# Vision-layer kernel: pixels projected before their norm, attended rows copied inside SBUF, last expert pair split

**Profiler page.** One profiled execution on the slowest core, in us unless ns is written; L12 is line 12 of the kernel. 1 busy time (PEld: TensorE's weight loads), 2 busy tenths in 40 slices (PEclk: granted clock), 3 DMA queues, 4 the chain that ended last, 5 costly groups with the idle time before them and its releaser, 6 DMA issues.

```text
span 93.8 us, 2352 instructions; the slowest of 8 cores (91.9 to 93.8 us)
## 1 busy us (share of the span) xinstructions
PE 83.8 (89%) x707; PEld 66.0 (70%) x707; DVE 57.0 (61%) x147; ACT 41.0 (44%) x102; POOL 38.2 (41%) x81
## 2 busy tenths in 40 slices
PE   3999898989999999979999999999999999999500
PEld 2775556878889878768996699877858767756200
DVE  3142348463753889794578788449774878442840
ACT  3200704482588976756351547761245322413000
POOL 3038034663367647322036543995313072066030
PEclk9999759999999999999999999999999999999996
DMA  0789999998300000000000000000000001000011
GB/s 8 152 159 275 265 271 354 362 334 322 157 9 3 0 7 0 0 0 7 0 0 0 0 7 3 0 0 0 7 0 0 0 7 30 5 3 0 3 49 49
DMA packets 2254, 6.68 MB, mean 71 GB/s; under 512 B 249, under 2 KB 1058, under 8 KB 2114
## 3 DMA queue, kind: packets, MB, share of 16 engines
q1 hardware_dynamic: 2242, 6.53, 24.0%
HBM read 6.22 MB, written 0.31 MB: 70 GB/s over the span
## 4 chain that ended last, share of the span: by engine, by line
PE 81%; DVE 7%; issue 5%; ACT 1%; POOL 1%; POOLq 1%; DVEq 0%; ACTq 0%
PE ps L743 18%; PE ps L630 13%; PE ps L593 11%; PE ps L750 7%; PE ps L691 5%; PE ps L665 5%; PE ps L677 5%; PE ps L651 4%; PE ps L702 3%; PE ps L728 3%; PE ps L725 2%; PE ps L601 2%; PE ps L585 2%; ACT xT L486 1%; PE ps L710 1%
## 5 line engine op out<-in xcount | busy, mean ns | idle before, releaser
L306 POOL TENSOR_TENSOR we_lo<-we,we_hi 128x512 fp32r<-128x512 f32 x8 | 10.0, 1274 | 5.7 <-ACT we_hi L448 5.7
L486 ACT ACTIVATE xT<-ps,cst 128x111 f32<-128x111 f32 (+1 forms) x18 | 6.2, 437 | 12.0 <-PE ps L574 12.0
L593 PE MATMUL ps<-wp,xT 128*111 128x256 f32 (+1 forms) x36 | 10.1, 439 | 1.1 <-ACT xT L486 1.1
L288 POOL TENSOR_SCALAR var_eps<-mv 111x1 f32<-111x1 f32 (+1 forms) x12 | 2.3, 189 | 19.5 <-DVE mv L852 8.2
L593 PEld LDWEIGHTS ps<-wp,xT 128*111 128x111 f32 (+1 forms) x36 | 6.5, 189 | 3.9 <-issue 3.0
L417 ACT ACTIVATE prob<-prob 101x592 f32<-101x592 f32 x8 | 5.6, 698 | 7.3 <-DVE prob L920 7.3
L743 PE MATMUL ps<-we_hi,tT_hi 128*111 128x512 f32 (+1 forms) x24 | 8.6, 440 | 0.1
L630 PE MATMUL ps<-tT,wb 128*128 128x74 f32 (+1 forms) x48 | 8.2, 314 | 0.0
L908 DVE TENSOR_TENSOR vbd<-ps,cst 111x512 f32<-111x512 f32 x8 | 5.4, 688 | 4.0 <-PE ps L651 4.0
L750 PE MATMUL ps<-idle 128*128 128x256 f32 x16 | 6.4, 585 | 1.6 <-DVE idle L1027 1.6
L691 PEld LDWEIGHTS ps<-vbd,pT 111*64 111x64 f32 (+2 forms) x192 | 6.2, 125 | 2.1 <-issue 1.8
(11 more groups left out here) (97 smaller groups left out, 158.9 us busy)
## 6 DMA issues: line engine op xcount, KB each, us to landing
we<-in_we SPq DMA_DIRECT2D x1, 2048.0 KB, 17.0
wp<-in_wp SPq DMA_DIRECT2D x2, 384.0 KB, 7.9
wa<-in_wa SPq DMA_DIRECT2D x1, 768.0 KB, 11.3
wb<-in_wb SPq DMA_DIRECT2D x1, 768.0 KB, 18.0
xt<-in_xt SPq DMA_DIRECT2D x2, 336.0 KB, 8.9
rows<-in_rows SPq DMA_DIRECT2D x1, 336.0 KB, 10.5
wa<-in_wa SPq DMA_DIRECT2D x1, 256.0 KB, 11.7
xt<-in_xt SPq DMA_DIRECT2D x1, 240.0 KB, 3.3
```

Of the source, the lines that this page charges most:

```text
L306: pool.tensor_tensor(we_lo[:, i, cut], we[:, i, cut], we_hi[:, i, cut].bitcast(F32), ALU.subtract).then_inc(welo_made, 1)
L486: act.activation(xT[t][:, f, :], bank(PIXELS[t][half])[:, k * m:(k + 1) * m], ACT.Identity, scale=cst[:, C_G + f:C_G + f + 1], bias=cst[:, ...
L593: last = pe.matmul(bank(EMBED[t])[0:ROWS[t], 0:D], xT[t][:, f, :], wp[:, f, :], start=False, stop=(f == FC - 1))
```

**Old kernel.**

| what | before |
|---|---|
| device time, median of 3 (lowest to highest) | 95.56 us (95.56 to 95.74) |
| profiled execution: device time | 95.35 us |
| profiled execution: span of the slowest core | 93.8 us |
| spans of the 8 cores | 91.9 to 93.8 us |
| mean granted TensorE clock of the cores | 0.973 to 0.996 |
| TensorE (PE) busy over the span | 83.8 us, 89% |
| VectorE (DVE), ScalarE (ACT), GpSimd (POOL) busy | 57.0, 41.0, 38.2 us |
| PE busy from 4 to 14 us, and granted clock there | 9.54 of 10 us, 0.83 |
| PE busy from 60 to 80 us | 19.98 of 20 us |
| PE busy from 80 to 88 us | 7.90 of 8 us |
| share of PE in the chain that ended last | 81% |

**Reference program.**

```python
# tokens: 36 patches of 768 pixels per image, plus one class token
patches = x.reshape(b, C, h, P, w, P).transpose(0, 2, 4, 3, 5, 1).reshape(b, h * w, P * P * C)
z = layernorm(patches, ln1_g, ln1_b)                  # over 768, eps 1e-5
z = einsum('bnp,pe->bne', z, W_proj) + b_proj         # 768 -> 256
z = layernorm(z, ln2_g, ln2_b)
h = concatenate([cls, z], axis=1) + pos_emb           # 37 rows of 256 per image
# attention 1: 16 heads of 16, softmax, output projection
h = layernorm(h + attn(h))
# attention 2 (no output projection) beside 8 experts, of which the top 2 of a gate count
attn_out = softmax(q @ k.T / sqrt(16)) @ v
moe_out = einsum('bsef,bse->bsf', einsum('bsd,edf->bsef', h, W_experts) + b_experts, combine)
out = layernorm(h + attn_out + moe_out)
```

**Patch.** It has five parts. The raw pixels are turned and projected; the first norm is put on afterwards as a product of three rows (minus the mean and the deviation twice, against the projected gain, the projected offset and the bias), and the second norm takes an epsilon scaled by the row's variance. Half of the turned pixels leave PSUM by VectorE. The `attend` product with the 0/1 matrix is gone: SyncE copies the attended rows inside SBUF by DMA, and VectorE adds them. The last expert pair is two products of 256 columns in two banks. The lists of all engines are laid anew, with four short filling products around the first transposes.

```diff
-TILE_PAIRS = (((0, 2),), ((1, 2), (2, 0)), ((2, 3), (3, 1)))
-STEPS = (("tok", "e1", "e3", "side", "att"), ("tok", "e1", "att", "side", "e3"), ("tok", "e1", "att", "side", "e3"))
+TILE_PAIRS = ((0,), (1, 2), (2, 3))
+CUT = 32
+STEPS = (("tok", "off", "e1", "e3", "side", "att"), ("tok", "off", "e1", "att", "side", "e3"), ("tok", "off", "e2", "side", "att", "e3"))
+SIDE = ((0, 2), (0, 2), (0, 1))
 BANK = 512
 IDLE = 256
-WARM = 8
+WARM = 4
...
+            def put_rows(p):
+                sp.wait_ge(o_made, PAIRS + p + 1)
+                for i in range(2):
+                    image = 2 * p + i
+                    t = max(k for k in range(TILES) if IMAGE0[k] <= image)
+                    r0 = S * (image - IMAGE0[t])
+                    for k0, k1 in ((0, CUT), (CUT, S)):
+                        sp.dma_start(arow[r0 + k0:r0 + k1, t, :], osb[AT * i + k0:AT * i + k1, p, :]).then_inc(in_att[t], 16)
+            def store(t):
                 sp.wait_ge(yn_made, t + 1)
                 sp.dma_start(a["out"][t, 0:LOADED[t], :], y[0:LOADED[t], t, :]).then_inc(in_out, 16)
+            put_rows(0)
+            put_rows(1)
+            put_rows(2)
+            store(0)
+            put_rows(3)
+            store(1)
+            store(2)
             sp.wait_ge(in_out, 16 * TILES)
...
+            def deviation(t):
+                m = ROWS[t]
+                pool.wait_ge(mv_made, t + 1)
+                pool.tensor_scalar(var_eps[0:m, 0, t:t + 1], mv[0:m, t, 1:2], EPS, 1.0, ALU.add, ALU.mult).then_inc(eps_added[0], 1)
+                pool.wait_ge(eps_added[0], t + 1)
+                if t == 0:
+                    pool.wait_ge(pack_made, 1)
+                pool.tensor_tensor(pack[0:m, t, EXT + 1:XR], var_eps[0:m, 0, t:t + 1].to_broadcast([m, 2]), half[0:m, :], ALU.pow
+                                   ).then_inc(std_made, 1)
+                pool.tensor_scalar(scaled_eps[0:m, t:t + 1], var_eps[0:m, 0, t:t + 1], EPS, 1.0, ALU.mult, ALU.mult).then_inc(eps2_made, 1)
...
-                for f in range(FC):
-                    half, k = divmod(f, FH)
-                    if k == 0:
-                        act.wait_ge(xT_ps, 2 * t + half + 1)
-                    act.activation(xT[t][:, f, :], bank(PIXELS[t][half])[:, k * m:(k + 1) * m], ACT.Identity,
-                                   scale=cst[:, C_G + f:C_G + f + 1], bias=cst[:, C_OFF + f:C_OFF + f + 1]).then_inc(xT_sb, 1)
+                act.wait_ge(xT_ps, 2 * t + 1)
+                for f in range(FH):
+                    act.activation(xT[t][:, f, 0:m], bank(PIXELS[t][0])[:, f * m:(f + 1) * m], ACT.Copy,
+                                   scale=cst[:, C_G + f:C_G + f + 1]).then_inc(xT_sb, 1)
+            def projected_rows():
+                act.wait_ge(ext_ps, 1)
+                act.activation(gc[0:EXT + 2, :], bank(EMBED[0])[0:EXT + 2, 0:D], ACT.Copy).then_inc(gc_made, 1)
+            def turned_stats(t):
+                m = ROWS[t]
+                act.wait_ge(row_ps, t + 1)
+                act.activation(srow[EXT:XR, t, 0:m], bank(KX)[EXT:XR, 0:m], ACT.Copy).then_inc(row_sb, 1)
...
-                pe.wait_ge(xn_made, t + 1)
+                pe.wait_ge(in_xt[t], 16)
                 if t == 0:
                     pe.wait_ge(in_cst, 16)
-                if t == 2:
-                    pe.wait_ge(xT_sb, FC)
                 for f in range(FC):
                     half, k = divmod(f, FH)
+                    if t == 2 and k == 0:
+                        pe.wait_ge((xT_sb, xR_sb)[half], FH)
                     last = pe.transpose(bank(PIXELS[t][half])[:, k * m:(k + 1) * m], xt[0:m, t, f * P:(f + 1) * P], ident[0:m, 0:m])
                     if k == FH - 1:
                         last.then_inc(xT_ps, 1)
-            def embed_bias(t):
-                m = ROWS[t]
-                if t == 0:
-                    pe.wait_ge(row_made, 1)
+            def keep_warm(k):
+                pe.matmul(bank(TURN)[:, 0:IDLE], idle[:, 0:P], idle[:, :], start=True, stop=True)
+            def embed_first(t):
+                m = XWIDE[t]
+                take(EMBED[t], *((gc_made, 1) if t == 0 else (zc_made, t + 1)))
+                if t == 0:
+                    pe.wait_ge(ext_made, 3)
+                    pe.wait_ge(in_wp[0], 16)
+                for f in range(FH):
+                    pe.wait_ge(xT_sb, FH * t + f + 1)
+                    pe.matmul(bank(EMBED[t])[0:m, 0:D], xT[t][:, f, 0:m], wp[:, f, :], start=(f == 0), stop=False)
+            def embed_rest(t):
+                m = XWIDE[t]
+                if t == 0:
+                    pe.wait_ge(in_wp[1], 16)
+                for f in range(FH, FC):
+                    pe.wait_ge(xR_sb, FH * t + f - FH + 1)
+                    last = pe.matmul(bank(EMBED[t])[0:m, 0:D], xT[t][:, f, 0:m], wp[:, f, :], start=False, stop=(t == 0 and f == FC - 1))
+                if t == 0:
+                    last.then_inc(ext_ps, 1)
+            def turn_stats(t):
+                m = ROWS[t]
+                take(KX, row_sb, t + 1)
+                pe.wait_ge(neg_made, t + 1)
+                pe.wait_ge(std_made, t + 1)
+                pe.transpose(bank(KX)[0:XR, 0:m], pack[0:m, t, :], ident[0:m, 0:m]).then_inc(row_ps, 1)
+            def shift(t):
+                m = ROWS[t]
+                if t == 0:
                     pe.wait_ge(in_bp, 16)
-                take(EMBED[t], zc_made, t + 1)
-                pe.matmul(bank(EMBED[t])[0:m, 0:D], ones[:, 0:m], bp[:, :], start=True, stop=False)
-            def embed(t):
-                for f in range(FC):
-                    if t == 0 and f * WP_PARTS % FC == 0:
-                        pe.wait_ge(in_wp[f * WP_PARTS // FC], 16)
-                    pe.wait_ge(xT_sb, FC * t + f + 1)
-                    last = pe.matmul(bank(EMBED[t])[0:ROWS[t], 0:D], xT[t][:, f, :], wp[:, f, :], start=False, stop=(f == FC - 1))
-                last.then_inc(u_ps, 1)
+                    pe.wait_ge(gc_made, 1)
+                pe.wait_ge(row_sb, t + 1)
+                if t == 0:
+                    take(KX, u_made, 1)
+                pe.matmul(bank(SHIFTED[t])[0:m, 0:D], srow[EXT:XR, t, 0:m], gc[EXT:XR, :], start=(t == 0), stop=True).then_inc(u_ps, 1)
...
-            def attend(t):
+            def offsets(t):
                 m = ROWS[t]
                 pe.wait_ge(in_be, 16)
-                take(KX, acc_made[t], count_through(t, "att"))
+                take(KX, acc_made[t], count_through(t, "off"))
                 pe.wait_ge(cT_sb, t + 1)
-                pe.matmul(bank(KX)[0:m, 0:D], combT[:, t, 0:m], be[:, :], start=True, stop=False)
-                for p, skip in TILE_PAIRS[t]:
-                    pe.wait_ge(o_made, PAIRS + p + 1)
-                    last = pe.matmul(bank(KX)[0:m, 0:D], place[:, skip * S:skip * S + m], osb[:, p, :],
-                                     start=False, stop=(p == TILE_PAIRS[t][-1][0]))
-                last.then_inc(at_ps, 1)
+                pe.matmul(bank(KX)[0:m, 0:D], combT[:, t, 0:m], be[:, :], start=True, stop=True).then_inc(be_ps, 1)
...
+            def last_expert(k):
+                t, e = TILES - 1, E - 2 + k
+                m, n0, b = ROWS[t], ROW0[t], LAST_TWO[k]
+                take(b, acc_made[t], count_through(t, f"e{e // 2}") - 1 + k)
+                if k == 0:
+                    pe.wait_ge(tTlo_made, t + 1)
+                terms = [(x, w, i) for x, w in ((tT_hi, we_hi), (tT_hi, we_lo), (tT_lo, we_hi)) for i in range(DC)]
+                for j, (x, w, i) in enumerate(terms):
+                    last = pe.matmul(bank(b)[0:m, 0:D], x[:, i, n0:n0 + m], w[:, i, e * D:(e + 1) * D],
+                                     start=(j == 0), stop=(j == len(terms) - 1))
+                last.then_inc(ex_ps, 1)
             pe.wait_ge(idle_made, 1)
             for k in range(WARM):
                 pe.matmul(bank(TURN)[:, 0:IDLE], idle[:, 0:P], idle[:, :], start=True, stop=True)
-            embed_bias(0)
-            embed_bias(1)
-            embed_bias(2)
+            keep_warm(0)
+            keep_warm(1)
+            keep_warm(2)
             turn_pixels(0)
-            embed(0)
+            keep_warm(3)
+            embed_first(0)
             turn_pixels(1)
-            embed(1)
+            turn_stats(0)
+            embed_first(1)
+            embed_rest(0)
+            turn_stats(1)
             turn_pixels(2)
+            embed_rest(1)
+            shift(0)
+            shift(1)
+            embed_first(2)
+            turn_stats(2)
+            embed_rest(2)
             turn_tokens(0)
-            embed(2)
-            turn_tokens(1)
+            shift(2)
             keys_in(0)
             queries_in(0)
+            turn_tokens(1)
             values_in(0)
             turn_tokens(2)
...
-            turn_probs(7)
+            outputs(7)
+            offsets(2)
             experts(2, 0)
             experts(2, 1)
             experts(2, 2)
-            outputs(7)
-            attend(2)
-            experts(2, 3)
```

(162 more changed lines are left out.)

147 lines of the change are left out of this document (82 added, 65 removed).

**Effect.** Faster: a run takes 0.92% less time than it did.

| what | before | after |
|---|---|---|
| device time, median of 4 (lowest to highest) | 95.62 us (95.56 to 95.74) | 94.81 us (94.49 to 94.95) |
| ratio, with 95% interval | | 0.9908 (0.9879 to 0.9937) |
| profiled execution, device time and span of the slowest core | 95.35 and 93.8 us | 94.49 and 92.9 us |
| PE busy | 83.8 us | 79.1 us |
| first score product, core 2 | 25.93 us | 25.39 us |

A forecast was written before the change was run, and what follows sets the result against it. TensorE was taken to bound the kernel from about 26 to 88 us. The terms summed as 95.56 - 2.7 - 0.5 - 0.3 + 0.4 = 92.5 us, rounded, with a range of 90.8 to 94.5 us.

The forecast's parts named there:

- Placing products off TensorE: Second attention and experts: products with the 0/1 matrix (0.58, 1.05, 1.10 us) leave TensorE's list, gaining 2.7 us in all.
- what leaves its list there shortens the chain: From about 26 to 88 us: TensorE works without a gap, so work removed from it shortens the kernel.
- Split of the last pair: Tail: VectorE scales one expert while TensorE multiplies the other, taking about 0.5 us off.
- Copies inside SBUF: Tile 2: results come by DMA, the last wanted only after four expert steps, so its landing was expected hidden.
- The first stage: Front of the kernel: close to neutral, 0.3 us of gain taken, with an uncertainty over one microsecond.
- The two terms that it did weigh: Front: full clock in the first tile's projection gives back up to 1.7 us; three three-row products cost about 0.5 us each.
- the three shift products: Front: three products with three rows, now on the chain, cost about 0.5 us each.
- The slow outcome that the forecast named: Front: lower clock through two projections (1.7 us), late first-tile tokens (2.5 us), ending near 96.2 us; slower by over 0.2%: 0.10.
- the new orders: Engine lists laid anew: may open small gaps, charged 0.4 us.

**Why the prediction was wrong.**

**The main cause.** "The rest of the kernel" is here the stretch from a core's first score product to the end of its span; it leaves out the first stage and its varying start. It is 67.9 us before the change and 67.4 us after, in the median of the eight cores. In this stretch TensorE's list ended 1.6 us sooner (62.1 us after the first score product before, 60.6 us after), but the kernel's end came only 0.5 us sooner, because the last stretch belongs to VectorE and GpSimd: the chain that ended last leaves TensorE for good at 73.2 us, before the change at 88.05 us. GpSimd adds up the side sum of the last tile (experts 0 to 3, scaled by ScalarE) until 85.79 us; only then does VectorE make its last four additions and scalings at 0.6 us each, while TensorE is done at 85.94 us. With the two additions taken out of VectorE's list and TensorE's left as it was, the rest of the kernel fell from 67.4 to 65.8 us. With the 2.7 us of placing products given back to TensorE in place of the copies, it rose by only 0.9 us.

**Placing products off TensorE, forecast 2.7 us.** The step that failed: "what leaves its list there shortens the chain". The rows showed TensorE full and 81% of the chain, and I took its whole list as worth its length. It failed twice. TensorE's list itself ended only 1.6 us sooner, as 1.2 us went into new idle time, among it two waits of 0.5 us for VectorE's attention outputs. And of what it did gain the side chain let only 0.5 us through. The longest of the three products had stood between the third and the last expert pair of the last tile, and in its shadow ScalarE, GpSimd and VectorE finished the side sum and added it. With it and the output products moved away, the side chain lay bare. Before the change VectorE worked almost without a gap from 86.76 us to 88.15 us, where the scalings of the last pair began, and GpSimd had the side sum ready only at 86.60 us; that trace already said that there was little slack. The removal is worth 0.9 us in the new order of the lists, as the kernel with the products put back shows.

**Split of the last pair, forecast 0.5 us.** It gained nothing: with the pair in one product again the rest took the same 67.4 us. It would hide a scaling only if VectorE stood waiting for TensorE's last product, and VectorE came to the pair at 87.16 us, 1.2 us after it.

**Copies inside SBUF, forecast hidden.** Borne out where it was tried: with GpSimd's roots put behind its side sums, taking the copies away moved the rest of the kernel by under 0.1 us. In the changed kernel it is read from the trace alone. SyncE needs about 0.66 us to issue each, so four copies of the last pair are issued from 81.71 to 84.39 us. The changed kernel adds the rows at 86.50 us. The trace has no landing time for these copies; the last traffic that can be theirs ended by 85.4 us, and two output stores landed 1.9 us after issue, which would put the last copy near 86.3 us (an estimate from its issue at 84.39 us). So the margin is small. The Trainium skill, page "DMA: Bandwidth & Descriptors", section "Anatomy of one DMA — SWDGE (gpsimd) path", puts a fixed cost of about 2.0 us on a DMA issued from GpSimd. These are issued from SyncE, where the 1.9 us of the stores lies close to it. Adding the rows ahead of the side sum, which would leave three steps behind the side sum in place of four, was not tried.

**The first stage, forecast 0.3 us of gain.** This was about right in sum: 0.5 us on core 2 of the profiled execution, and 0.8 less the 0.5 us behind it, so about 0.3 us, in the timed runs. But that it came out right is luck. The forecast let the first projection start hardly before 10 us; it started at 9.00 us, 1.4 us sooner than before, and most of that was lost again behind it. The two terms that it did weigh were real. On core 2 TensorE's mean granted clock was 0.74 between 9 and 12 us and 0.69 between 12 and 15 us, so part of the time at 1.2 GHz and part at 2.4, after the one-row products (7.91 to 9.42 us), six transposes and a wait of 0.46 us; with full-size filling products in their place it is 1.00 in both; the first tile's projection takes 1.5 us per half in place of 4.5 us for the whole, which gives back 1.5 us. That the filling products did it is not shown by itself: six of the eight cores had 1.00 there before the change too. Against it, from the first projection to the first score product core 2 now takes 16.4 us, before 15.5 us, even with the better clock: shift products, turned statistics and their hand-overs ate more than the clock gave back: 2.4 us by the difference. The forecast had charged 1.5 us for the three shift products, which take 1.67 us on the chain, and nothing for the rest. On core 0, where the clock had held before, the first score product came later than before, 24.40 against 23.97 us.

The slow outcome that the forecast named, a clock at its lower level through two projections (1.7 us) and a late first tile (2.5 us), did not occur; on top of the forecast of 92.5 us these terms make 96.7 us, not the 96.2 us that was given.

**What the forecast left out.** The change also loads 37 columns in place of 64 for half of the output products of the attention, a line that its description does not name. It makes these products quicker, 0.82 us a group before and 0.64 us after, eight groups. Putting the wide ones back cost 0.8 us. So without this line the rest of the kernel would take 68.2 us, against 67.9 us before: all other parts of the change together lose about 0.3 us there, although the placing products are gone from TensorE. I had charged the new orders 0.4 us. That term was too small: if the worths add up, which was not tested, 0.9 us for the placing products and 0.8 us for the narrower ones stand against a gain of 0.5 us, so the new orders and the added offset step cost about 1.2 us (an estimate). Which of them costs what was not measured one by one.

**What to carry to other kernels.**

A full engine at 80% of the chain is worth shortening only as far as the next chain allows. Before adding up removed work, look at the last five microseconds of every other engine: one that works almost without a gap up to the moment it is released has little slack, and the cut will stop there. Work that looks wasteful may be the shadow in which another engine finishes; when it is taken away, the order of what it covered has to be moved ahead with it. And when lists are fixed, moving a step on a side engine can cost more than it frees, as it did when GpSimd's last roots were put behind its first side sums (0.7 us more).

**What the runs showed of the hardware.**

VectorE's normalisation of a tile took 0.41 us alone, at 90.21 us, and 0.75 us at 83.44 us, while a GpSimd addition ran from 83.28 to 84.04 us; it ended 0.15 us after that. The one at 76.56 us did the same (0.74 us, beside a GpSimd addition from 76.42 us), where the two before the change, with no GpSimd addition beside them, took 0.40 and 0.41 us. The Trainium skill, "SBUF — State Buffer", section "Who interferes with whom", states that VectorE's `tensor_scalar` in a two-port mode and GpSimd shut each other out of a shared port pair for a whole instruction. By that rule the one that starts later blocks until the other ends. The trace agrees in the order and in when the late one ends, on both occasions 0.15 us after GpSimd; that is less than the 0.41 us the step takes alone, so part of it seems to pass before or beside the wait. The change's lists put two of these normalisations opposite a side sum, at 0.33 us each. In these places it cost nothing, as the trace reads: within two steps VectorE waited 1.57 us and 0.65 us for GpSimd's side sum.

The spread between cores was not expected either. The stretch from the first score product to the end agrees within 0.15 us on eight cores, while the first projection started between 7.43 and 9.06 us. On three cores its start is now released by the DMA of the projection weights, and these (8.85, 9.00 and 9.06 us) are the slowest, with spans of 92.6, 92.9 and 92.7 us.
